# The two 33-key tails of a pair of groups turned and multiplied as one block of 66 rows

**Trace summary.** One profiled execution on the slowest core, in us unless ns is written; L12 is line 12 of the kernel. 1 busy time (PEld: TensorE's weight loads), 2 busy tenths in 40 slices (PEclk: granted clock), 3 DMA queues, 4 the chain that ended last, 5 costly groups with the idle time before them and its releaser, 6 DMA issues. The chain is left out here.

```text
span 2243.0 us, 33933 instructions
## 1 busy us (share of the span) xinstructions
PE 2172.1 (97%) x11044; PEld 1546.4 (69%) x11044; DVE 1308.7 (58%) x4451; ACT 700.5 (31%) x1989; POOL 209.0 (9%) x230
## 2 busy tenths in 40 slices
PE   7999999999999999999999999999899999879998
PEld 5777677777767777776767777776566666465665
DVE  4736446473644647374554747364557777667885
ACT  2333233233333323233332423333223232212222
POOL 0000000000000000000000000000133333223332
PEclk9999999999999999999999999999899999979999
DMA  7100000010000000000000101011010000000000
GB/s 276 29 20 26 19 22 28 22 28 13 28 22 22 28 13 28 22 28 22 22 19 22 28 22 28 19 32 63 3 41 1 1 0 0 29 1 20 15 19 24
DMA packets 44344, 62.16 MB, mean 28 GB/s; under 512 B 4481, under 2 KB 40001, under 8 KB 43394
## 3 DMA queue, kind: packets, MB, share of 16 engines
q1 hardware_dynamic: 44290, 61.45, 8.6%
HBM read 54.00 MB, written 4.29 MB: 26 GB/s over the span
## 5 line engine op out<-in xcount | busy, mean ns | idle before, releaser
L315 PE MATMUL psLane<-hid,WkT 128*128 128x289 f32 x1536 | 407.5, 410 | 0.0
L322 PE MATMUL psLane<-WvT,hid 128*128 128x384 f32 x1024 | 352.0, 489 | 0.0
L315 PEld LDWEIGHTS psLane<-hid,WkT 128*128 128x128 f32 x1536 | 282.2, 189 | 78.2
L501 ACT ACTIVATE probs<-psLane,nmax 128x289 f32<-128x289 f32 x256 | 126.0, 497 | 455.8 <-DVE nmax L603 455.8
L322 PEld LDWEIGHTS psLane<-WvT,hid 128*128 128x128 f32 x1024 | 188.0, 190 | 112.6
L469 ACT ACTIVATE KT<-psLane 96x289 f32<-96x289 f32 (+2 forms) x384 | 155.5, 405 | 190.3 <-PE psLane L315 188.1
L615 DVE TENSOR_TENSOR O<-psLane,rinv 128x384 f32<-128x384 f32 x64 | 35.7, 558 | 271.1 <-PE psLane L355 248.8
L641 DVE MAX8 top<-work 128x8 f32<-128x257 f32 x512 | 180.3, 415 | 2.7
L305 PE MATMUL psLane<-xnT,WqT 128*128 128x128 f32 x1536 | 178.1, 276 | 0.0
L305 PEld LDWEIGHTS psLane<-xnT,WqT 128*128 128x128 f32 x1536 | 174.0, 192 | 1.7
L381 PE MATMUL psLane<-WoT,OT 128*128 128x512 f32 x384 | 170.2, 600 | 1.4 <-DVE OT L621 1.4
(11 more groups left out here) (185 smaller groups left out, 3248.5 us busy)
## 6 DMA issues: line engine op xcount, KB each, us to landing
hid<-in_ctxT SPq DMA_DIRECT2D x64, 514.0 KB, 3.8
y<-X SPq DMA_DIRECT2D x16, 256.0 KB, 2.1
X<-in_x SPq DMA_DIRECT2D x1, 3840.0 KB, 14.2
WqT<-in_WqT SPq DMA_DIRECT2D x4, 768.0 KB, 11.3
WoT<-in_WoT SPq DMA_DIRECT2D x1, 3072.0 KB, 21.0
Vtail<-Vlat SPq DMA_DIRECT2D x64, 48.0 KB
w_qkv<-in_w_qkv SPq DMA_DIRECT2D x2, 1536.0 KB, 6.4
w_ffn<-in_w_ffn SPq DMA_DIRECT2D x2, 1024.0 KB, 8.5
```

Of the source, the lines that this page charges most:

```text
L315: mm = pe.matmul(out[:, 0:S], WkT[:, c, P * k:P * k + P], hid[:, j, c, :], start=(c == 0), stop=(c == DC - 1))
L322: mm = pe.matmul(out[:, 0:KW], hid[:, j, c, P * s:P * s + P], WvT[:, c, :], start=(c == 0), stop=(c == DC - 1))
L501: act.activation(probs[:, g, :], psS[:, g % 2, 0:S], ACT.Exp, bias=nmax[:, g:g + 1], scale=XSCALE, accum_out=rsum[:, j % 2, g:g + 1]).then ...
```

**Old kernel.**

| what | value |
|---|---|
| measured time, median (lowest to highest) of 3 | 2243.41 us (2241.38 to 2246.32) |
| profiled execution, span | 2243.0 us |
| busy over the span: TensorE matmul, weight load | 2172.1 us (97%), 1546.4 us (69%) |
| busy over the span: VectorE, ScalarE, GpSimd | 1308.7 (58%), 700.5 (31%), 209.0 (9%) |
| from 40 to 1600 us (cross-attention): TensorE matmul busy | 1557.42 of 1560 us, granted clock 1.00 |
| same stretch: VectorE, ScalarE, GpSimd busy | 850.67, 527.58, 8.77 us |
| score matmuls L333, 96 rows, 289 columns | x512, mean 416 ns of one |
| key projections L315, 128 rows, 289 columns | x1536, mean 410 ns of one |
| value matmuls of the tail L355, 33 rows, 96 columns | x512, mean 310 ns of one |
| value matmuls L353, 128 rows, 96 columns | x512, mean 282 ns of one |

**Reference program.**

```python
hidden = jnp.concatenate([context, latents], axis=1)      # 257 + 32 = 289 keys
q = (latents @ Wq.T).reshape(b, q_len, H, HD)             # H = 16, HD = 96
k = (hidden @ Wk.T).reshape(b, s_len, KV, HD)             # KV = 4
v = (hidden @ Wv.T).reshape(b, s_len, KV, HD)
...
scores = jnp.einsum('bkgqd,bksd->bkgqs', q, k) * scale
attn = jax.nn.softmax(scores.astype(jnp.float32), axis=-1).astype(q.dtype)
out = jnp.einsum('bkgqs,bksd->bkgqd', attn, v)
...
return out @ Wo.T
```

**Modification.** The probabilities of the 33 last keys of the two groups of a pair, 2h and 2h+1, are copied side by side by GpSimd (128 x 66) and turned in one transpose to 66 rows. V of the tail is laid out block-diagonally: for each pair 66 rows x 192 columns, the even group's 33 rows over the first 96 columns, the odd group's over the last 96, zeros elsewhere (written once at the start). One matmul with 192 columns per pair adds both tails. The two groups of a pair now share one accumulation: it is opened by the even group's first matmul and closed by the tail. The loads of Vtail go from 5 to 10 per tile, each with half the columns.

```diff
--- before.py
+++ after.py
@@ -25,6 +25,8 @@
 NKT = KW // P
 S = CTX + L
 TAIL = L + 1
+PAIR = 2 * TAIL
+TAIL_LOADS = 2 + 2 * TB
 XSCALE = 1.0 / float(np.sqrt(np.float32(HD)))
 TOPK = 20
 GONE = -3.0e38
@@ -109,9 +111,12 @@
         KT = sb("KT", [HD, 2, KVH, S])
         V = sb("V", [P, 2, 2, KW])
         Vlat = sb("Vlat", [P, KW])
-        Vtail = sb("Vtail", [TAIL, TB, KW])
+        Vtail = sb("Vtail", [PAIR, TB, 2, 2 * HD])
         probs = sb("probs", [P, KVH, S])
-        probsT = sb("probsT", [P, 2, 3, P])
+        probsT = sb("probsT", [P, 2, 2, P])
+        probsTail = sb("probsTail", [PAIR, 2, P])
+        tails = sb("tails", [P, 2, 2, TAIL])
+        unit = sb("unit", [P, 2])
         O = sb("O", [P, KW])
         OT = sb("OT", [P, NKT, G, TB, L])
         work = sb("work", [P, DC, CTX])
@@ -163,6 +168,7 @@
         rmax_done = sem("rmax_done")
         nmax_ready = sem("nmax_ready")
         exp_done = sem("exp_done")
+        tails_ready = sem("tails_ready")
         pt_filled = sem("pt_filled")
         pt_evac = sem("pt_evac")
         av_done = sem("av_done")
@@ -229,6 +235,7 @@
             sp.dma_start(x_v[:, 1:NT], a["x"][:, 1:NT]).then_inc(x_in, 16)
             sp.dma_start(WoT[:], a["WoT"]).then_inc(wo_in, 16)
 
+            sp.wait_ge(zero_done, 4)
             sp.wait_ge(vlast_evac, 1)
             sp.dma_start(vlast_dram, O[0:B, :]).then_inc(vlast_out, 16)
             sp.wait_ge(vlast_out, 16)
@@ -236,11 +243,16 @@
             def load_tail(t):
 
                 wait(sp, av_done, 16 * t)
-                sp.dma_start(Vtail[0:1, :, :].rearrange("a j n -> a (j n)"),
-                             vlast_dram[bass.ts(t, TB), :].rearrange("(a j) n -> a (j n)", a=1)).then_inc(vtail_in, 16)
+                vlast = vlast_dram[bass.ts(t, TB), :].rearrange("(a j) (h n) -> a j h n", a=1, h=2)
+                for odd in range(2):
+                    at, cols = TAIL * odd, slice(HD * odd, HD * odd + HD)
+                    sp.dma_start(Vtail[at:at + 1, :, :, cols], vlast[:, :, :, cols]).then_inc(vtail_in, 16)
                 wait(sp, kv_evac, kv(t - 1, 20) + 1)
                 for j in range(TB):
-                    sp.dma_start(Vtail[1:TAIL, j, :], Vlat[L * j:L * j + L, :]).then_inc(vtail_in, 16)
+                    vlat = Vlat[L * j:L * j + L, :].rearrange("p (h n) -> p h n", h=2)
+                    for odd in range(2):
+                        at, cols = TAIL * odd + 1, slice(HD * odd, HD * odd + HD)
+                        sp.dma_start(Vtail[at:at + L, j, :, cols], vlat[:, :, cols]).then_inc(vtail_in, 16)
 
             load_tail(0)
 
@@ -264,18 +276,36 @@
         def _(pool):
             pool.memset(neghalf[:], -0.5).then_inc(zero_done, 1)
             pool.memset(top_last[:], GONE).then_inc(zero_done, 1)
-            pool.wait_ge(zero_done, 2)
+            pool.memset(Vtail[:], 0.0).then_inc(zero_done, 1)
+            pool.memset(unit[:], 1.0).then_inc(zero_done, 1)
+            pool.wait_ge(zero_done, 4)
 
             def rstd_of(t):
                 wait(pool, xn_ready, t)
                 pool.wait_ge(veps_ready, t + 1)
                 pool.tensor_tensor(rstd[:], veps[:], neghalf[:], ALU.pow).then_inc(rstd_ready, 1)
 
+            def next_rstd():
+                pool.wait_ge(xn_ready, NT)
+                norm_rstd(pool, n1, 0, 0, small0, neghalf)
+
+            def gather_tails(t, j, h):
+
+                b = TB * t + j
+                pool.wait_ge(exp_done, 4 * b + 2 * h + 2)
+                wait(pool, pt_filled, 4 * b + 2 * h - 2)
+                own = probs[:, 2 * h:2 * h + 2, 2 * P:S]
+                pool.tensor_tensor(tails[:, h], own, unit[:].unsqueeze(2).to_broadcast([P, 2, TAIL]), ALU.mult).then_inc(tails_ready, 1)
+
+            def body(t, first, last):
+                for j in range(TB):
+                    for h in range(2):
+                        if (j, h) == (1, 1):
+                            next_rstd() if last else rstd_of(t + 1)
+                        gather_tails(t, j, h)
+
             rstd_of(0)
-            with pool.Fori(1, NT) as t:
-                rstd_of(t)
-            pool.wait_ge(xn_ready, NT)
-            norm_rstd(pool, n1, 0, 0, small0, neghalf)
+            over_tiles(pool, body)
 
         @block.tensor
         def _(pe):
@@ -337,8 +367,11 @@
                 at = 4 * (TB * t + j) + g
                 pe.wait_ge(exp_done, at + 1)
                 wait(pe, pt_evac, at - 1)
-                for k, (lo, hi) in enumerate(((0, P), (P, 2 * P), (2 * P, S))):
-                    mm = pe.transpose(psPT[0:hi - lo, g % 2, P * k:P * k + P], probs[:, g, lo:hi], ident[:])
+                for k in range(2):
+                    mm = pe.transpose(psPT[:, g % 2, P * k:P * k + P], probs[:, g, P * k:P * k + P], ident[:])
+                if g % 2:
+                    pe.wait_ge(tails_ready, 2 * (TB * t + j) + g // 2 + 1)
+                    mm = pe.transpose(psPT[0:PAIR, 1, 2 * P:3 * P], tails[:, g // 2].rearrange("p g n -> p (g n)"), ident[:])
                 mm.then_inc(pt_filled, 1)
 
             def values(t, j, g):
@@ -346,14 +379,17 @@
                 pe.wait_ge(pt_evac, 4 * b + g + 1)
                 if g == 0:
                     pe.wait_ge(kv_evac, kv(t, 5 * j + 4) + 1)
-                    pe.wait_ge(vtail_in, 80 * (t + 1))
+                    pe.wait_ge(vtail_in, 16 * TAIL_LOADS * (t + 1))
                     wait(pe, o_evac, b)
                 out = psO[:, HD * g:HD * g + HD]
                 cols = slice(HD * g, HD * g + HD)
-                pe.matmul(out, probsT[:, g % 2, 0, :], V[:, j % 2, 0, cols], start=True, stop=False)
-                pe.matmul(out, probsT[:, g % 2, 1, :], V[:, j % 2, 1, cols], start=False, stop=False)
-                pe.matmul(out, probsT[0:TAIL, g % 2, 2, :], Vtail[:, j, cols],
-                          start=False, stop=True).then_inc(av_done, 1)
+                pe.matmul(out, probsT[:, g % 2, 0, :], V[:, j % 2, 0, cols], start=(g % 2 == 0), stop=False)
+                mm = pe.matmul(out, probsT[:, g % 2, 1, :], V[:, j % 2, 1, cols], start=False, stop=False)
+                if g % 2:
+                    h = g // 2
+                    mm = pe.matmul(psO[:, 2 * HD * h:2 * HD * h + 2 * HD], probsTail[:, h, :], Vtail[:, j, h, :],
+                                   start=False, stop=True)
+                mm.then_inc(av_done, 1)
 
             def next_turn():
 
@@ -477,7 +513,7 @@
                 act.activation(V[:, j % 2, s, :], psKV[:, kv_bank(t, 5 * j + 3 + s), 0:KW], ACT.Copy).then_inc(kv_evac, 1)
 
             def evac_v_latents(t):
-                wait(act, vtail_in, 80 * t)
+                wait(act, vtail_in, 16 * TAIL_LOADS * t)
                 act.wait_ge(kv_filled, kv(t - 1, 20) + 1)
                 act.activation(Vlat[:], psKV[:, kv_bank(t - 1, 20), 0:KW], ACT.Copy).then_inc(kv_evac, 1)
 
@@ -505,9 +541,10 @@
                 at = 4 * (TB * t + j) + g
                 act.wait_ge(pt_filled, at + 1)
                 wait(act, av_done, at - 1)
-                act.activation(probsT[:, g % 2, 0:2, :].rearrange("p a q -> p (a q)"), psPT[:, g % 2, 0:2 * P], ACT.Copy)
-                act.activation(probsT[0:TAIL, g % 2, 2, :], psPT[0:TAIL, g % 2, 2 * P:3 * P],
-                               ACT.Copy).then_inc(pt_evac, 1)
+                ins = act.activation(probsT[:, g % 2].rearrange("p a q -> p (a q)"), psPT[:, g % 2, 0:2 * P], ACT.Copy)
+                if g % 2:
+                    ins = act.activation(probsTail[:, g // 2, :], psPT[0:PAIR, 1, 2 * P:3 * P], ACT.Copy)
+                ins.then_inc(pt_evac, 1)
 
             act.wait_ge(vlast_filled, 1)
             act.activation(O[0:B, :], psS[0:B, 0, 0:KW], ACT.Copy).then_inc(vlast_evac, 1)
@@ -688,7 +725,7 @@
             dve.wait_ge(table_in, 80)
             choose_adapters()
             build_bands()
-            dve.wait_ge(zero_done, 2)
+            dve.wait_ge(zero_done, 4)
             dve.wait_ge(x_in, 16)
             dve.wait_ge(vlast_out, 16)
```

**After the run.** Change in run time: -4.8%.

The changed kernel takes 2136.64 us (median; 2136.32 to 2136.84) against 2244.78 us before, a ratio of 0.9521 with a 95% interval of 0.9507 to 0.9534: 108 us less, near the low end of the stated range. (The kernel before was timed twice: its median is 2244.78 us here and 2241.5 us beside the experiments, its single executions lie between 2240.4 and 2246.8 us.) The profiled execution has a span of 2134.4 us at the same mean granted clock, 0.989 against 0.988.

A forecast was written before the change was run, and what follows sets the result against it. TensorE was taken as the bound (busy 1557.4 of 1560 us). Savings of 0.80, 0.66 or 0.40 us plus 0.11 for turning, times 128 pairs, gave 65 to 116 us, likeliest about 88: 2156 us, range 2134 to 2188.

The forecast's parts named there:

- the stated range: Whole changed kernel: 2134 to 2188 us around a predicted 2156 us.
- each 33-row pass carries some 0.20 us of surplus: Value multiplications: a 33-row tail pass takes 0.285 us, while its 96 columns are worth only 0.084 us.
- a pair takes 1.10 us afterwards: Value multiplications per pair of groups: 1.90 us before; 1.10 us after if 66 rows behave like full ones, saving 0.80 us.
- The middle case: Value multiplications per pair: 1.24 us after the change with full passes at 0.112 us, saving 0.66 us.
- The inference from the score matmuls: Tail passes: 66 rows may behave like full ones, as 96-row score matmuls do, 416 against 410 ns.
- the case in which the surplus stays: Value multiplications per pair: 1.50 us after the change, saving 0.40 us.
- the likeliest value: Total saving over 128 pairs: about 88 us, within 65 to 116 us.
- one turning pass fewer: Turning of the tail probabilities: one pass fewer saves 0.11 us more per pair, times 128 pairs.
- the gather on GpSimd fits: Before the odd group's turning: a 128x256 GpSimd operation takes 0.64 us; room is 1.8 us, some 2.4 until the odd tail.
- The strongest case against: Gather and handshakes take 3.3 us, not about 1; each pair waits 0.9 us for 0.7 saved: about 2268 us; slower 0.03.
- ScalarE's fewer evictions are off the path: ScalarE loses 128 short evictions, which do not lie on the path.

**Why the prediction was right.**

**The main cause.** TensorE bounds the cross-attention (busy 1557 of 1560 us before, 1452 of 1460 after, granted clock 1.00 in both), so what its passes occupy is the time. Most of the gain comes from the height of the tail block, not from doing half as many tails: with the kernel before left as it was but for 66 rows in each tail call, 33 of them zeros, the time fell from 2241.5 to 2159.2 us, 82 of the 108 us; with 64 rows it stayed at 2245.5 us. A block of 33 or 64 rows among 128-row blocks cost 0.33 us per call here, in three places: the call ahead of it (0.32 us instead of 0.22), its own two passes (0.38 instead of 0.23), and the pass behind it (0.30 instead of 0.22 for a call of V); for the merged block of 192 columns it was 0.36 us. The changed kernel's 66 rows are just above that step; cut to 64 of them it took 2182.3 us instead of 2136.6. The rest of the gain is smaller: one merged tail of 192 columns in place of two of 96 was worth 15 us, the gather with its merged turning 7.5 us. These three make 105 us against the 2241.5 us that the kernel before took beside these runs. Why the step is there stays open.

The Trainium skill, page "TensorEngine Tiling (Array Packing)", section "Key Properties", says that changing the tiling mode drains TensorE, and under "Available Configurations" it lists modes of 128, 64 and 32 rows. If blocks of 33 and 64 rows run in the 64-row mode and those of 66 and 96 in the full one, the step lies where the traces have it, with a cost at both edges of the block. That is an inference: no run shows the mode or a drain. A switch alone would not account for it either, since the second pass inside a 33- or 64-row block begins 0.19 us behind the first (0.11 with 66 rows), where nothing is switched. Nor does a run tell the number of rows from the highest partition that they reach, as every block here starts at partition 0.

The Trainium skill, page "TensorE: Matmul & The Clock Gate", section "Step-by-step: what each phase is for", says that a weight load can be pulled ahead of running matmuls where the row groups don't conflict or where it goes to the background buffer, and that the row count does not matter for its timing. The first fits the loads seen here: the first load of a tail begins 0.08 us ahead of its matmul at 66 rows and together with it at 64. The second nearly holds as well: one load took 184 ns at 33 and at 64 rows and 191 ns at 66. So the step is in when the load and its pass begin, and not in how long the load is.

**The step that each 33-row pass carries some 0.20 us of surplus over the time of its columns.** Right in kind, wrong in size and place. It had been read as 1.90 us for twelve passes of a pair, less eight full passes at 0.095 us. Full passes in a stream really occupy 0.112 us, with 96 columns as with 128, so the surplus within the pair was 1.90 - 12 x 0.112 = 0.56 us rather than 0.8, 0.14 us for each tail pass, and some of that lay in the full calls beside the tails. The 0.19 us from which the 0.095 was taken is the first call of a pair, behind passes with more columns; the calls behind it take 0.22. Another part of the cost lay outside the pair, behind its last tail.

**The step that a pair takes 1.10 us afterwards if 66 rows behave like full ones, 1.24 with full passes at 0.112, 1.50 if the surplus stays.** The middle case came: 1.22 us. The inference from the score matmuls (96 rows, 416 ns against 410 ns of 128 rows at the same columns) that more than 33 rows may be enough was the step that carried the prediction, and it held at 66. That was in part luck: neither 33 nor 96 rows tell where between them the step lies, and it lies between 64 and 66. With two rows less the case in which the surplus stays would have come: its sum is 65 us, and the changed kernel cut to 64 rows was 59 us faster than the kernel before.

**The size, 88 us predicted and 108 measured.** The middle case was worth 99 us by its own sum (0.66 us for the value multiplications and 0.11 us for the turning of the probabilities, times 128); the likeliest value was put below it, and no reason was given. Read from start to start over the two traces, from 40 us to the last tail, the value multiplications fell from 242.4 to 161.5 us, by 80.9 us (84 by the sum), and the turning from 87.5 to 74.7 us, by 12.8 us (14 by the sum). What the sum lacked is outside: passes that the change doesn't touch got 11.8 us shorter, because the pass behind a 33-row tail is longer too (the first score pass behind one took 0.35 us before and 0.25 us after). These are the key projections (3.6 us), the scores (3.6), the V projections (3.3) and the query projections (1.3). Together that is 105.5 us, and the last turning of O comes 105.4 us earlier. The remaining 3 us lie behind it, where the change does nothing; they were not followed up, and single executions of the kernel before differ by more.

**The step that one turning pass fewer gives 0.11 us per pair, 14 us.** About right for the turning itself, high for the time. Between the two kernels that differ in the gather and the merged turning alone (both 66 rows high, both with four tail passes per pair) the turning fell by 12.0 us (86.7 to 74.7, start to start), while calls of V, V projections of the latents and scores got 2.8 us longer. Left are 7.5 us by medians, 10.5 by the profiled spans. Why the others got longer was not followed up.

**The step that the gather on GpSimd fits.** Right, with less room than was counted. The gather takes 0.30 us, and from the end of the exponentials to its own end 0.47 us pass in the median pair and 0.56 us at most, where about 1 had been allowed. The 1.8 to 2.4 us of room had been read at one place. The changed kernel has 1.6 us to spare in the median pair, but 0.28 us in 14 of the 128 pairs and none in the last, where TensorE waited 0.2 us for the gather, the only such wait. The strongest case against, a gather that with its handshakes takes 3.3 us and makes the kernel slower, would have needed about six times the longest of these. The doubled loads of Vtail cost one wait of 1.9 us in the first tile.

**The step that ScalarE's fewer evictions are off the path.** It fits. ScalarE's busy time fell by 17 us (700.5 to 683.7), but the waits of TensorE's weight loads for the turned probabilities only from 10.2 to 8.5 us; the kernel with 66 padded rows kept all evictions and was still 82 us faster than the kernel before.

**What to carry to other kernels.**

When short blocks stand between full ones on a busy TensorE, read the start of the pass behind them and of the weight load, not the duration of the short one: here the short pass looked 28 ns longer than a full one (310 against 282 ns) and cost 0.33 us per call, 0.15 us in its own two passes and the rest in what stood around it. Before merging blocks, pad one to more than 64 rows with zeros on both operands; here that small edit brought three quarters of the gain, and the merging proper most of the rest. When another engine is put in the way, read its margin at the tightest place and not at one: here it was 1.6 us in the median pair and 0.28 us or less in 15 of 128. When a rework mixes fewer instructions with another shape, run the shape alone.

**What the runs showed of the hardware that was not expected.**

- The step between 64 and 66 rows: 2245.5 against 2159.2 us for the same kernel, and 2182.3 against 2136.6 us for the changed one. Between 33 and 64 rows nothing moved (ratio 1.0009, interval 0.9998 to 1.0019).
- The cost is not in the short passes alone: it sits 0.10 us ahead of them, 0.15 us in the two and 0.08 to 0.10 us behind them.
- A float32 pass of 96 columns in a stream occupies 0.112 us, as much as one of 128; one merged 66-row call of 192 columns occupies 0.36 us where two of 96 take 0.45.
